# A two-layer spectral convolution: repeated operands written by the copies, a ring of three quarters for g, and an eighth weight buffer

## The chip, the cores and the metric

The kernel runs on the 8 cores of one Trainium2 chip, one image of the batch on each. Each core has TensorE (PE), VectorE (DVE), ScalarE (ACT), GpSimd (POOL) and the queue of SyncE (SP), which issues nearly all transfers. The cores exchange nothing but share the memory. The metric is the device time of the slowest core in microseconds.

## The reference

Two layers over `x` of shape (8, 256, 256, 64). Each normalises by groups of two channels, takes a 2D Fourier transform, multiplies some low modes by a 64 x 64 complex matrix each, and transforms back. Layer 0 has a 1x1 convolution and Silu besides.

```python
def _L0_conv_ref(X, W_res, b_res, fw0, fw1):
    res = X @ W_res + b_res
    X_ft = jnp.fft.rfft2(Xc, s=(r, r), norm='ortho')
    top = jnp.einsum('bixy,ioxy->boxy', X_ft[:, :, :modes, :modes], w0)
    bot = jnp.einsum('bixy,ioxy->boxy', X_ft[:, :, r - modes:, :modes], w1)
    ...
    return jax.nn.silu(Xo + res)

def _L1_conv_ref(X, kernel_re, kernel_im):
    Xf = jnp.fft.rfftn(X, axes=(-3, -2), norm='forward')
    Yf = Yf.at[:, :M0F, :M1].set(jnp.einsum('xyij,bxyj->bxyi', kernel[:M0F, :M1], Xf[:, :M0F, :M1]))
    Yf = Yf.at[:, -M0B:, :M1].set(jnp.einsum('xyij,bxyj->bxyi', kernel[-M0B:, :M1], Xf[:, -M0B:, :M1]))
    return jnp.fft.irfftn(Yf, axes=(-3, -2), s=(s1, s2), norm='forward')

x = x + _L0_conv_ref(_gn(x), L0_conv_W_res, L0_conv_b_res, L0_conv_fw0, L0_conv_fw1)
x = x + _L1_conv_ref(_gn(x), L1_conv_kernel_re, L1_conv_kernel_im)
```

Here `modes` is 16, `M0F` and `M0B` are 16 and `M1` is 17.

## The kernel before, in words

The whole image of a core (16 MB) stays in `k_x`. Each engine runs three stages in the order in which they are written; there is no planner. What is said below of an order is the order of the code.

**Stage 1, `forward0`.** `x` arrives in 16 loads, TensorE transforms along rows (L188) and columns (L284), and six weight blocks of layer 0 are loaded.

**Mix (`Mix`).** One step for each `ky` (16 in layer 0, 17 in layer 1) with one block of weights of 1 MB, 36 TensorE records (L570). Four steps make a set; ScalarE copies a set's sums as a rounded high part `yh` (L618), VectorE makes the low part `yl` (L649), and `select` (L546) sorts both into the banks. `Mix.sync` loads a new block as soon as the step that used its slot has been counted in `mixed`. After the last set, `keep` copies the sorted sums into `y` (L598 on VectorE, L620 on ScalarE, four copies each). In layer 1 it does so in two pieces, channels 0 to 3 and then 4 to 63.

**Columns.** The inverse transform wants, for each channel, the 34 columns of `y` three times side by side (102 columns) as TensorE's stationary operand. POOL writes these repeats from `y` into a ring of four blocks of four channels (L673).

**Stage 2, `pixels0`, the inverse bank.** `Inverse` makes `g`, the column-inverse, bank by bank: TensorE (L732) into one of four PSUM banks, ScalarE a high part into `g_hi`, a ring of two (L741), VectorE the sum into `g` (L755). The image's 256 columns are four quarters of eight tiles each. A narrow bank is 8 channels by one quarter (64 columns), 8 matmuls; a wide one is 4 channels by two quarters, 4 matmuls. `g` holds two quarters. The first 16 banks are wide and are made ahead of the tiles; the others are narrow, eight in tiles 8 to 15 and eight in tiles 16 to 23, as `ahead(n)` says.

**Stage 2, the tiles.** For each of 32 tiles of 8 columns, TensorE does the residual (L860, 16 records, from `xt`, a ring of three that SP loads at L828), then two row matmuls (L769); ScalarE does Silu in place (L908), VectorE adds into `x` (L950). There are two z slots, so residual n waits for add n-2. SP loads xt n when tile n-3's rows are done; between them it loads the first weights of layer 1. In tiles 24 to 31 and behind them, units of the forward transform of layer 1 are laid in between (L188, L197, L892, L899, L930, L939).

**Stage 3, `pixels1`.** After the second mix, 32 steps: two column matmuls (L1004), the high part by ScalarE (L1030), the sum by VectorE for each third bank (L1057), else by POOL (L1050) from a raw copy (L1029), two row matmuls (L1018), VectorE's add into `x` (L1067), and the store. TensorE runs three banks of columns ahead.

## Time and profile before

| | us |
|---|---|
| median of three timed runs | 380.1 (378.87 to 380.68) |
| the profiled execution, its own time | 378.12 |
| its span, slowest core (core 5) | 376.3 |
| spans of the eight cores | 367.3 to 376.3 |
| PE busy | 310.5 (83%) |
| DVE busy | 188.4 (50%) |
| ACT busy | 174.9 (46%) |
| POOL busy | 90.4 (24%) |
| transferred | 86.40 MB, mean 230 GB/s |

A busy share is an average over stages with different limits. A line such as `L732 PE MATMUL k_banks<-k_inv_w,p_ring` names the kernel's line, the engine, the operation and output<-inputs; the x behind it is the count, and the bracket at the end says how long the engine was idle ahead of it and who ended that. PEclk is the granted clock of TensorE in tenths of full speed.

### The profile page before, as it was taken

To read this page: it belongs to the slowest core of one execution; us is meant where nothing else is said; L and a number is where in the kernel's file an instruction comes from. 1 tells how busy PE (TensorE), PEld (TensorE's weight loads), DVE (VectorE), ACT (ScalarE), POOL (GpSimd) and SP (SyncE) were. 2 spreads that over 40 slices of the span, in tenths; PEclk is the share of its full clock that TensorE was granted. 3 is DMA by queue.
4 is the path that set the end of the run, shared out by engine and by line. 5 is a ranking of instruction groups with operands and counts; after the bars stand their busy time and mean duration, and the time that the engine had idled before them with its cause. 6 is when DMAs were issued, how large, how long until landed. Compare 5 with 4: busy or idle time off the path is not lost. (4 is left out here: it accounts for less than half of the span.)

```text
span 376.3 us, 7566 instructions; the slowest of 8 cores (367.3 to 376.3 us)
## 1 busy us (share of the span) xinstructions
PE 310.5 (83%) x3048; PEld 227.0 (60%) x3048; DVE 188.4 (50%) x426; ACT 174.9 (46%) x327; POOL 90.4 (24%) x106
## 2 busy tenths in 40 slices
...
PEclk9999999986795857999999999999998666555665
...
GB/s 195 319 350 330 348 343 347 306 322 313 319 328 20 2 37 309 211 175 178 170 169 168 280 224 169 71 268 0 2 16 327 320 308 154 96 332 358 347 356 297
DMA packets 17774, 86.40 MB, mean 230 GB/s; under 512 B 2432, under 2 KB 3148, under 8 KB 11468
## 3 DMA queue, kind: packets, MB, share of 16 engines
...
q10 hardware_dynamic: 1036, 0.71, 0.8%
...
q14 instruction: 10, 0.08, 0.1%
...
## 5 line engine op out<-in xcount | busy, mean ns | idle before, releaser
L188 PE MATMUL k_banks<-k_x,k_rows_h 128*64 128x512 f32 x256 | 63.8, 620 | 20.8 <-DMA k_x<-in_x 20.8
L860 PE MATMUL k_banks<-k_wscaled,p_xt 128*128 128x128 f32 x512 | 68.0, 290 | 1.7 <-DVE k_x L950 1.5
L860 PEld LDWEIGHTS k_banks<-k_wscaled,p_xt 128*128 128x128 f32 x512 | 64.1, 203 | 5.0 <-DVE k_x L950 3.6
L673 POOL CAST p_ring<-p_y 102x408 fp32r<-102x408 f32 x48 | 41.0, 900 | 87.7 <-DVE p_y L598 49.5
L950 DVE TENSOR_TENSOR k_x<-k_x,k_banks 128x1024 f32<-128x1024 f32 x32 | 39.0, 1221 | 45.4 <-ACT k_banks L908 45.4
L908 ACT ACTIVATE k_banks<-k_banks 128x1024 f32<-128x1024 f32 x32 | 32.2, 1009 | 43.4 <-PE k_banks L769 43.4
L188 PEld LDWEIGHTS k_banks<-k_x,k_rows_h 128*64 128x64 f32 x256 | 16.0, 139 | 49.0 <-issue 31.4
L440 ACT ACTIVATE first_squares<-k_x 128x1024 bf16<-128x1024 f32 x32 | 33.5, 1049 | 18.6 <-DMA k_x<-in_x 18.6
L1067 DVE TENSOR_TENSOR k_x<-k_x,k_banks 128x1024 f32<-128x1024 f32 x32 | 37.9, 1214 | 4.1 <-PE k_banks L1018 4.1
L1018 PE MATMUL k_banks<-p_g,k_inv_h 102*128 102x512 f32 x64 | 33.6, 624 | 4.1 <-DVE k_x L1067 2.6
L455 DVE COPY w_rows<-k_banks 128x512 f32<-128x512 f32 x16 | 11.1, 691 | 44.4 <-PE k_banks L188 44.4
L1050 POOL TENSOR_TENSOR p_g<-p_raw,p_hi 102x512 fp32r<-102x512 f32 x21 | 26.8, 1282 | 6.1 <-ACT p_hi L1030 5.8
L673 POOL CAST p_repeats<-p_y 102x408 fp32r<-102x408 f32 x16 | 14.4, 906 | 50.3 <-DVE p_y L598 50.3
L732 PEld LDWEIGHTS k_banks<-k_inv_w,p_ring 102*102 102x102 f32 x192 | 22.8, 186 | 4.2 <-DVE p_g L755 2.1
L769 PE MATMUL k_banks<-p_g,k_inv_h 102*128 102x512 f32 x64 | 23.9, 460 | 1.5 <-DVE p_g L755 1.5
L732 PE MATMUL k_banks<-k_inv_w,p_ring 102*102 102x64 f32 (+1 forms) x192 | 23.6, 271 | 1.3 <-DVE p_g L755 1.1
L755 DVE TENSOR_TENSOR p_g<-k_banks,p_g_hi 102x512 fp32r<-102x512 f32 x32 | 21.2, 685 | 6.9 <-ACT p_g_hi L741 6.8
L741 ACT ACTIVATE p_g_hi<-k_banks,k_lo 102x512 fp32r<-102x512 f32 x32 | 21.1, 686 | 6.4 <-PE k_banks L732 4.8
L570 PE MATMUL k_banks<-w_ring,m_xw 128*32 128x128 f32 (+2 forms) x432 | 17.0, 306 | 8.2 <-issue 6.2
L1030 ACT ACTIVATE p_hi<-k_banks,k_lo 102x512 fp32r<-102x512 f32 x32 | 21.8, 688 | 2.8 <-PE k_banks L1004 2.0
L570 PE MATMUL k_banks<-f_g_w,m_xw_xw 128*32 128x128 f32 (+2 forms) x360 | 16.5, 321 | 7.6 <-issue 6.1
L1004 PEld LDWEIGHTS k_banks<-k_inv_w,p_repeats 102*102 102x102 f32 x64 | 16.6, 267 | 8.0 <-POOL p_repeats L673 2.2
...
## 6 DMA issues: line engine op xcount, KB each, us to landing
...
w_ring<-in_w SPq DMA_DIRECT2D x12, 1024.0 KB, 24.4
...
```

What stands on the lines that cost most here:

```text
L188: mm = self.nc.tensor.matmul(self.pd(n)[RP * a:RP * (a + 1)], self.k["rows_h"][:, j * RP:(j + 1) * RP], src(a, j), start=(j == 0), stop=(j ...
L440: nc.scalar.activation(squares[:, g % 2], x[:, CG * g:CG * (g + 1)].rearrange("p c j w -> p (c j w)"), ACT.Square, accum_out=ss[:, 0, g:g ...
L570: mm = nc.tensor.matmul(self.sums(n)[QUADRANT * g:QUADRANT * g + rows, first * C:(first + len(modes)) * C], self.xw[at][:, sign, kx * PAIR ...
L673: self.nc.gpsimd.tensor_copy(to, src.broadcast_to(to.shape)).then_inc(self.repeated, 1)
L732: mm = self.nc.tensor.matmul(self.ps[0:SPLITS * IR, m % self.BANKS, i * n:(i + 1) * n], self.columns.stationary(at + i), self.tab[:, q * Q ...
L769: return self.nc.tensor.matmul(z, self.k["inv_h"][:, j * P:(j + 1) * P], self.g[:, q % 2 * QT + i], start=False, stop=True, skip_group_che ...
L860: nc.tensor.matmul(by_column[:, :, 2 * i:2 * i + 2], xt[:, slot(n), (i * J + j) * P:(i * J + j + 1) * P], k["wscaled"][:].rearrange("p (o ...
L908: nc.scalar.activation(here, here, ACT.Silu).then_inc(silu, 1)
L950: nc.vector.tensor_tensor(here, here, z[:, n % 2].rearrange("p j (c w) -> p j c w", w=WB), ALU.add).then_inc(added, 1)
L1018: mm = nc.tensor.matmul(z[:, m % 2, j], k["inv_h"][:, j * P:(j + 1) * P], g[:, m % RING], start=True, stop=True, skip_group_check=True)
L1050: nc.gpsimd.tensor_tensor(g[:, m % RING], raw[:, m % RING], hi[:, m % RING].bitcast(F32), ALU.add).then_inc(done_p, 1)
L1067: nc.vector.tensor_tensor(here, here, z[:, n % 2].rearrange("p j (c w) -> p c j w", w=W), ALU.add).then_inc(added, 1)
```

## The change

1. `keep` writes `y` in its repeated form itself: for each channel, three times 34 columns. TensorE reads the stationary operand out of `y`. POOL's repeats and their ring are gone. In stage 3 the second piece is copied behind the first bank's high part (ScalarE) and sum (VectorE).
2. `g` becomes a ring of three quarters: `g03` for quarters 0 and 3, `g12` for quarters 1 and 2. Eight narrow banks of quarter 0 are made ahead of the tiles, sixteen wide ones of quarters 1 and 2 in tiles 0 to 7, eight narrow ones of quarter 3 in tiles 8 to 15. Residual 1 stands between banks 3 and 4. The high part is written straight into `g` and summed in place.
3. `yh` and `yl` become rings of two; a high part waits (`selected`) until its place was sorted.
4. Layer 1's weights have eight slots in a new layout. The first four are loaded at tiles 19, 21, 27 and 29, three after the last tile, the eighth when the column transforms are done. The table `cols_w1` is loaded between xt 16 and xt 17, and SP waits there for all inverse banks (`all_done`), since the table's place was `y`'s.
5. ScalarE does a Silu on one element ahead of the first mix.

```diff
-        self.y = y[:].rearrange("p (r c) -> p r c", c=C)
+        self.y = y[:].rearrange("q (c s r) -> q c s r", c=C, s=SPLITS)
...
-                of = parts[rows, n, 0:to.shape[1] * C].rearrange("p (k c) -> p k c", c=C)
+                of = parts[rows, n % self.PY, 0:to.shape[1] * C].rearrange("p (k c) -> p k c", c=C)
...
-        if n == self.sets - 1:
-            mm.then_inc(self.turned, 1)
+        mm.then_inc(self.turned if n == self.sets - 1 else self.selected, 1)
...
-            src = self.region(g, ab).rearrange("p (k c) -> p k c", c=C)[:, :, first:last]
-            to = self.y[:, ab * KX + KGROUP[g]:ab * KX + KGROUP[g + 1], first:last]
-            if (first, last) == (0, C):
-                to, src = to.rearrange("p k c -> p (k c)"), src.rearrange("p k c -> p (k c)")
-            copy(to, src).then_inc(kept, 1)
+            src = self.region(g, ab).rearrange("p (s k c) -> p c s k", s=1, c=C)[:, first:last]
+            to = self.y[:, first:last, :, ab * KX + KGROUP[g]:ab * KX + KGROUP[g + 1]]
+            copy(to, src.broadcast_to(to.shape)).then_inc(kept, 1)
...
-                nc.scalar.activation(self.yh[:, n], self.sums(n), ACT.Copy).then_inc(self.high, 1)
-        for piece in range(len(self.pieces)):
-            self.keep(act, piece, self.ACT_KEEPS, lambda to, src: nc.scalar.activation(to, src, ACT.Copy), self.kept_a)
+                if n >= self.PY:
+                    act.wait_ge(self.selected, n - self.PY + 1)
+                nc.scalar.activation(self.yh[:, n % self.PY], self.sums(n), ACT.Copy).then_inc(self.high, 1)
+
+    def keep_scalar(self, act, piece):
+        self.keep(act, piece, self.ACT_KEEPS, lambda to, src: self.nc.scalar.activation(to, src, ACT.Copy), self.kept_a)
...
+    BUFS = 3
+    XT = 3
+
+    PARTS = ((0, 1, GB), (1, 2, 2 * GB), (3, 1, GB))
+    FIRST, TOTAL = GB, GB * QUARTERS
...
+        self.g = t.sb("g12", [SPLITS * IR, 2 * QT, C, WB], F32R)
+        self.xt = t.sb("xt", [P, self.XT, J * PAIRS * P])
+        self.g0 = t.sb("g03", [SPLITS * IR, QT, C, WB], F32R)
+        self.y = t.sb("y", [YR, C * SPLITS * IR], F32R)
...
+        for q, wide, count in self.PARTS:
+            if m < count:
+                n = GC // wide
+                return q, wide, m * n, n
+            m -= count
+
+    def banks_for(self, q):
+
+        return sum(count for first, _, count in self.PARTS if first <= q)
+
+    def free(self, eng, m, pixels):
+
+        q, _, first, _ = self.place_of(m)
+        if q >= self.BUFS and first == 0:
+            eng.wait_ge(pixels, QT * (q - self.BUFS + 1))
...
+    def buffer(self, q):
+
+        b = q % self.BUFS
+        return self.g[:, (b - 1) * QT:] if b else self.g0[:]
...
+        self.free(act, m, pixels)
         act.wait_ge(self.summed, m + 1)
-        if m >= self.HIGHS:
-            act.wait_ge(self.done, m - self.HIGHS + 1)
-        self.nc.scalar.activation(self.hi[:, m % self.HIGHS], self.ps[0:SPLITS * IR, m % self.BANKS], ACT.Copy,
-                                  scale=self.k["lo"][0:SPLITS * IR, 1:2]).then_inc(self.high, 1)
+        self.nc.scalar.activation(self.to(m), self.sums(m), ACT.Copy, scale=self.k["lo"][0:SPLITS * IR, 1:2]).then_inc(self.high, 1)
...
+        self.nc.vector.tensor_tensor(self.to(m), self.sums(m), self.to(m).bitcast(F32), ALU.add).then_inc(self.done, 1)
...
     q, i = divmod(n, QT)
-    bounds = [0] + [b + 2 for b in range(GB - 1)] + [GB]
-    return [GB * (q + 1) + b for b in range(bounds[i], bounds[i + 1])] if Inverse.WIDE <= q + 1 < QUARTERS else []
+    first, count = {0: (GB, 2 * GB), 1: (3 * GB, GB)}.get(q, (0, 0))
+    lead = 2 if q == 0 else 0
+    per = count // QT
+    return range(first + (min(count, per * i + lead) if i else 0), first + min(count, per * (i + 1) + lead))
+
+
+def stationary(y, c):
+
+    return y[:, c * SPLITS * IR:(c + 1) * SPLITS * IR]
...
+    W1_AT = {2 * QT + 3: 0, 2 * QT + 5: 1, 3 * QT + 3: 2, 3 * QT + 5: 3}
...
-            if n == XT:
-                sync.wait_ge(mix.turned, 1)
-                weights.load(sync, 0)
-            if n == XT + 2:
+            if n == 2 * QT:
+                G.all_done(sync)
                 sync.dma_start(cols_w1, d["cols_w1"]).then_inc(cols_in, 16)
-            if n in (FIRST_UNIT + 3, FIRST_UNIT + 5):
-                weights.load(sync, 1 + (n - FIRST_UNIT - 3) // 2)
-        sync.wait_ge(pixels, TILES - 2)
-        G.all_done(sync)
-        weights.load(sync, 3)
+            if n in W1_AT:
+                weights.load(sync, W1_AT[n])
         sync.wait_ge(pixels, TILES)
-        for r in range(4, weights.early):
+        for r in range(len(W1_AT), weights.early):
...
         residual(0)
-        pe.wait_ge(mix.kept_a, 1)
-        pe.wait_ge(mix.kept_d, 1)
+        mix.wait_kept(pe, 0)
+        for m in range(G.BANKS):
+            G.tensor(pe, m)
         residual(1)
-        for m in range(G.FIRST):
+        for m in range(G.BANKS, G.FIRST):
             G.tensor(pe, m)
         for n in range(TILES):
...
+        act.wait_ge(spectrum0.tables_split, spectrum0.tables)
+        nc.scalar.activation(k["warm"][:], k["pixels"][:, 0:1], ACT.Silu)
         mix.scalar(act)
+        mix.keep_scalar(act, 0)
...
-        mix.wait_kept(pool, 0)
-        G.gpsimd(pool)
...
-            pe.wait_ge(columns_of_y.repeated, m * GCW // Columns.BLOCK + 1)
+            if m in (0, mix.PY):
+                mix.wait_kept(pe, m > 0)
             if m >= PG and by_dve[m - PG]:
                 split_done(pe, m - PG)
             elif m >= PG:
                 pe.wait_ge(high, m - PG + 1)
             for i in range(GCW):
-                mm = nc.tensor.matmul(sums(m)[:, i * W:(i + 1) * W], columns_of_y.stationary(m * GCW + i), k["inv_w"][:],
+                mm = nc.tensor.matmul(sums(m)[:, i * W:(i + 1) * W], stationary(y, m * GCW + i), k["inv_w"][:],
...
+        mix.keep_vector(dve, 0)
         for m in range(BANKS + LEAD):
+            if m == 1:
+                mix.keep_vector(dve, 1)
...
+    SETS = [P, Mix.PY, KSLOTS * C]
...
-        with Tiles(nc, "f1_g") as p:
-            of_xt, of_g = p.sb("w_xt", [P, 2, S]), p.sb("w", [P, 4, S])
...
+        with Tiles(nc, "w1") as p:
+            ring1 = p.sb("ring", [P, 7, S])
+            spec1, u0, u1 = p.sb("spec", [P, spec_size(L1)]), p.sb("u0", [P, FR, C]), p.sb("u1", [P, FR, C])
...
+            of_u = p.sb("w", [P, 1, S])
...
-        weights1 = Weights(t, "w1", slots(spare) + g_slots[:2] + xt_slots[::-1] + g_slots[2:], d["w1"], 7)
+        weights0 = Weights(t, "w0", slots(ring0[:, 4:6], ring0[:, 0:4], late0), d["w0"], 6)
+        weights1 = Weights(t, "w1", slots(ring1, of_u), d["w1"], ring1.shape[1])
```

SP in the tiles before: `p0_xt` are the loads of the tiles, `f1_cols` is the table, the others are weights of layer 1.

```order
L828 DMA p0_xt<-in_xt 128x1024 x4
L475 DMA f1_w<-in_w1 128x2048
L828 DMA p0_xt<-in_xt 128x1024 x2
L833 DMA f1_cols<-in_cols_w1 128x272
L828 DMA p0_xt<-in_xt 128x1024 x22
L475 DMA f1_g_w<-in_w1 128x2048
```

And SP there now, with what each waits for.

```order
L814 DMA p0_xt<-in_xt 128x1024 [waits c_pixels] x14
L817 DMA w1_cols<-in_cols_w1 128x272 [waits k_g0_done]
L814 DMA p0_xt<-in_xt 128x1024 [waits c_pixels] x3
L475 DMA w1_ring<-in_w1 128x2048
L814 DMA p0_xt<-in_xt 128x1024 [waits c_pixels] x2
L475 DMA w1_ring<-in_w1 128x2048
```

The table load stands behind xt 16 (the last of the 14) and not behind xt 5, with a wait for the inverse banks ahead of it; the first weight load moves from xt 3 to xt 19.

TensorE from the end of the first mix to tile 4 before (L860 residual, L732 inverse banks, L769 rows).

```order
L860 MATMUL k_banks<-k_wscaled,p0_xt 128x64x2 x16
L732 MATMUL k_banks<-k_inv_w,p0_ring 102x128 x64
L769 MATMUL k_banks<-p0_g,k_inv_h 128x512 x4
L860 MATMUL k_banks<-k_wscaled,p0_xt 128x64x2 x8
L769 MATMUL k_banks<-p0_g,k_inv_h 128x512 x2
L860 MATMUL k_banks<-k_wscaled,p0_xt 128x64x2 x8
L769 MATMUL k_banks<-p0_g,k_inv_h 128x512 x2
```

The same now (L841 residual, L720 inverse banks, L747 rows).

```order
L841 MATMUL k_banks<-k_wscaled,p_xt 128x64x2 x8
L720 MATMUL k_banks<-k_inv_w,p_y 102x64 x32
L841 MATMUL k_banks<-k_wscaled,p_xt 128x64x2 x8
L720 MATMUL k_banks<-k_inv_w,p_y 102x64 x32
L747 MATMUL k_banks<-p_g,k_inv_h 128x512 x2
L720 MATMUL k_banks<-k_inv_w,p_y 102x128 x16
L747 MATMUL k_banks<-p_g,k_inv_h 128x512 x2
L720 MATMUL k_banks<-k_inv_w,p_y 102x128 x8
L841 MATMUL k_banks<-k_wscaled,p_xt 128x64x2 x8
L747 MATMUL k_banks<-p_g,k_inv_h 128x512 x2
```

Ahead of the first rows stand 64 narrow matmuls and not 64 wide ones, that is half the banks; 24 wide ones (six banks) now stand between the rows of tile 0 and the residual of tile 2.

VectorE at the start of stage 3 before (L598 copies into `y`, L1057 sum, L1067 add).

```order
L598 CAST p_y<-k_banks 102x5x4
L598 CAST p_y<-k_banks 102x4x4 x3
L598 CAST p_y<-k_banks 102x5x60
L598 CAST p_y<-k_banks 102x4x60 x3
L1057 TENSOR_TENSOR p_g<-k_banks,p_hi 102x512
L1067 TENSOR_TENSOR k_x<-k_x,k_banks 128x1024
```

And now (L595 copies, L1034 sum, L1047 add).

```order
L595 CAST p_y<-k_banks 102x12x5
L595 CAST p_y<-k_banks 102x12x4 x3
L1034 TENSOR_TENSOR p_g<-k_banks,p_hi 102x512
L595 CAST p_y<-k_banks 102x180x5
L595 CAST p_y<-k_banks 102x180x4 x3
L1047 TENSOR_TENSOR k_x<-k_x,k_banks 128x1024
```

The large copies are three times as long and stand behind the first sum.

## Rows read from the trace of the kernel before

**Rows 1.** The page: the span; TensorE's granted clock in 40 slices of 9.4 us.

```profile
span 376.3 us, 7566 instructions; the slowest of 8 cores (367.3 to 376.3 us)
...
PEclk9999999986795857999999999999998666555665
```

**Rows 2.** The chain that ended last: start us, us, what; the second mix.

```profile
286.50 4.24 issue
...
297.00 18.84 DMA f_g_w<-in_w
...
315.88 1.56 PE k_banks L570 x28
```

**Rows 3.** The timeline, first mix's end to tile 2: start us, us, engine, line.

```profile
118.01 5.78 PE L860 MATMUL k_banks<-k_wscaled,p_xt 128*128 128x128 f32 x32
118.14 1.48 DVE L598 CAST p_y<-k_banks 102x320 fp32r<-102x320 f32 x4 [1.16 <-PE k_banks L546]
...
123.55 1.66 PE L732 MATMUL k_banks<-k_inv_w,p_ring 102*102 102x128 f32 x16
...
136.96 2.07 PE L769 MATMUL k_banks<-p_g,k_inv_h 102*128 102x512 f32 x4 [1.50 <-DVE p_g L755]
...
143.97 1.20 PE L769 MATMUL k_banks<-p_g,k_inv_h 102*128 102x512 f32 x2
```

**Rows 4.** The timeline: rows of tiles 3, 8, 16, 24; and around tile 15.

```profile
147.17 0.70 PE L769 MATMUL k_banks<-p_g,k_inv_h 102*128 102x512 f32 x2
...
159.17 0.71 PE L769 MATMUL k_banks<-p_g,k_inv_h 102*128 102x512 f32 x2
...
180.78 0.68 DVE L755 TENSOR_TENSOR p_g<-k_banks,p_g_hi 102x512 fp32r<-102x512 f32 x1
...
181.39 1.95 PE L860 MATMUL k_banks<-k_wscaled,p_xt 128*128 128x128 f32 x16
...
183.10 0.71 PE L769 MATMUL k_banks<-p_g,k_inv_h 102*128 102x512 f32 x2
...
207.03 0.71 PE L769 MATMUL k_banks<-p_g,k_inv_h 102*128 102x512 f32 x2
```

**Rows 5.** Windows of 2 us: length, PE busy (records), PEclk, DMA share, GB/s.

```profile
122.00:124.00 2.00, 2.00 (x21) 0.97 0.03 8
...
290.00:292.00 2.00, 1.26 (x25) 0.50 1.01 315
...
296.00:298.00 2.00, 1.29 (x33) 0.95 1.00 320
```

**Rows 6.** The tile `xt`: from a load's issue to its landing, 32 loads.

```profile
DMA to landing us min/median/max: 3.1/3.8/17.7
```

**Rows 7.** Groups by line: ns min/median/max, first to last start; then two with busy us and mean ns.

```profile
L598 DVE CAST p_y<-k_banks x12: 164/396/492, 118.1 to 320.7; 102x256 fp32r<-102x256 f32 x3, 102x16 fp32r<-102x16 f32 x3, 102x240 fp32r<-102x240 f32 x3, 102x320 fp32r<-102x320 f32 x1
L620 ACT ACTIVATE p_y<-k_banks x12: 177/392/444, 118.1 to 320.4; 102x256 fp32r<-102x256 f32 x3, 102x16 fp32r<-102x16 f32 x3, 102x240 fp32r<-102x240 f32 x3, 102x320 fp32r<-102x320 f32 x1
L930 DVE COPY f_y_u<-k_banks x16: 606/614/637, 215.5 to 263.2; 128x264 f32<-128x264 f32 x16
L606 ACT ACTIVATE m_xw<-w_spec,k_st x16: 391/411/415, 75.8 to 103.0; 128x68 f32<-128x68 f32 x16
L950 DVE TENSOR_TENSOR k_x<-k_x,k_banks 128x1024 f32<-128x1024 f32 x32 | 39.0, 1221 | 45.4 <-ACT k_banks L908 45.4
L908 ACT ACTIVATE k_banks<-k_banks 128x1024 f32<-128x1024 f32 x32 | 32.2, 1009 | 43.4 <-PE k_banks L769 43.4
```

**Rows 8.** The timeline: end of the second mix and start of stage 3.

```profile
306.85 2.13 PE L570 MATMUL k_banks<-f_g_w,m_xw_xw 128*32 128x128 f32 x36 [0.41 <-DMA f_g_w<-in_w]
...
320.78 1.18 PE L1004 MATMUL k_banks<-k_inv_w,p_repeats 102*102 102x256 f32 x4 [1.54 <-POOL p_repeats L673]
...
324.30 1.22 DVE L1067 TENSOR_TENSOR k_x<-k_x,k_banks 128x1024 f32<-128x1024 f32 x1 [1.31 <-PE k_banks L1018]
...
331.41 2.34 DVE L1067 TENSOR_TENSOR k_x<-k_x,k_banks 128x1024 f32<-128x1024 f32 x2
```

More of the change, by code:

```diff
@@ L648, in vector @@
                 dve.wait_ge(self.high, n + 1)
-                nc.vector.scalar_tensor_tensor(out=self.yl[:, n], in0=self.yh[:, n].bitcast(F32), scalar=-1.0, in1=self.sums(n),
+                nc.vector.scalar_tensor_tensor(out=self.yl[:, n % self.PY], in0=self.yh[:, n % self.PY].bitcast(F32), scalar=-1.0, in1=self.sums(n),
                                                op0=ALU.mult, op1=ALU.add).then_inc(self.low, 1)
-        for piece in range(len(self.pieces)):
-            self.keep(dve, piece, self.DVE_KEEPS, nc.vector.tensor_copy, self.kept_d)
@@ L724, in tensor, with to, sums @@
+    def to(self, m):
+        q, wide, first, channels = self.place_of(m)
+        return self.buffer(q)[:, 0:wide * QT, first:first + channels].rearrange("r i c w -> r c i w")
+    def buffer(self, q):
+        b = q % self.BUFS
+        return self.g[:, (b - 1) * QT:] if b else self.g0[:]
+    def sums(self, m):
+        wide = self.place_of(m)[1]
+        return self.ps[0:SPLITS * IR, m % self.BANKS].rearrange("r (c i w) -> r c i w", i=wide * QT, w=WB)
     def tensor(self, pe, m):
@@ L726, in tensor @@
             pe.wait_ge(self.done, m - self.BANKS + 1)
-        pe.wait_ge(self.columns.repeated, self.blocks_before(m + 1))
         q, wide, first, channels = self.place_of(m)
         n = wide * QW
-        at = self.blocks_before(m) * Columns.BLOCK
         for i in range(channels):
-            mm = self.nc.tensor.matmul(self.ps[0:SPLITS * IR, m % self.BANKS, i * n:(i + 1) * n], self.columns.stationary(at + i),
+            mm = self.nc.tensor.matmul(self.ps[0:SPLITS * IR, m % self.BANKS, i * n:(i + 1) * n], stationary(self.y, first + i),
@@ L744, in vector @@
     def vector(self, dve, m, pixels):
-        q, wide, first, channels = self.place_of(m)
-        if q >= 2 and first == 0:
-            dve.wait_ge(pixels, QT * (q - 1))
+        self.free(dve, m, pixels)
         dve.wait_ge(self.high, m + 1)
-        def by_channel(sums):
-            return sums.rearrange("r (c i w) -> r c i w", i=wide * QT, w=WB)
-        to = self.g[:, q % 2 * QT:(q % 2 + wide) * QT, first:first + channels].rearrange("r i c w -> r c i w")
-        self.nc.vector.tensor_tensor(to, by_channel(self.ps[0:SPLITS * IR, m % self.BANKS]), by_channel(self.hi[:, m % self.HIGHS].bitcast(F32)),
-                                     ALU.add).then_inc(self.done, 1)
+        self.nc.vector.tensor_tensor(self.to(m), self.sums(m), self.to(m).bitcast(F32), ALU.add).then_inc(self.done, 1)
@@ L963, in pixels0, with pixels1 @@
     return Stage(sync, tensor, scalar, vector, gpsimd, spectrum)
-def pixels1(nc, t, k, x, y, repeats, g, hi, raw, out_dram, weights, spectrum1, norm1, banks, mix_args):
+def pixels1(nc, t, k, x, y, g, hi, raw, out_dram, weights, spectrum1, norm1, banks, mix_args):
     GCW = BANK // W
@@ L1023, in scalar @@
         mix.scalar(act)
+        mix.keep_scalar(act, 0)
         for m in range(BANKS):
+            if m == 1:
+                mix.keep_scalar(act, 1)
             act.wait_ge(summed, m + 1)
```

102 lines of the change are left out of this document (25 added, 77 removed).

## The prediction

> **What bounds the kernel now.** I read the page first: a span of 376.3 us, and a granted clock that is low in slices 14 and 15 (132 to 151 us) and again from slice 31 on [rows 1]. The profiled execution took 378.12 us, so 1.8 us lie around the span; the median of the three timed runs is 380.1, 2.0 above it. The sum is made on the profiled execution and then set on the median.
>
> The chain of waits shows what ends last late in the kernel: 18.84 us of it is one wait for second-layer weights, until 315.83; only then comes the last mixing step [rows 2]. So the second mix is bound by the DMA. After it the chain goes through the copies into `y`, POOL's repeats, and then TensorE and VectorE in turn.
>
> The timeline shows the two other places. Between the end of the first mix (118.1) and the first tile (136.96), TensorE works off two residuals, then makes 16 inverse banks in 13.4 us, waiting bank by bank for ScalarE and VectorE [rows 3]. In the tiles TensorE is full: 2.40 us a tile without an inverse bank (tiles 3 to 8, 147.17 to 159.17, five tiles in 12.0) and 2.99 with one narrow bank (159.17 to 183.10, eight tiles with eight banks) [rows 4].
>
> **The change part by part.**
>
> *Copies that write `y` three times over (first layer).* VectorE's four copies grow from 320 + 3 x 256 = 1088 elements to 3264. The slope of a copy is (492 - 164) / (320 - 16) = 1.08 ns an element on VectorE and (444 - 177) / 304 = 0.88 on ScalarE [rows 7]. VectorE: 1.48 us [rows 3] + 2176 x 1.08 ns = 3.83 us, so the copies end at 118.14 + 3.83 = 122.0 and not 119.6. The trace has no read that steps 256 bytes in PSUM, so this is bounded: nothing is gained below the contiguous slope, since no row of these engines has a lower one for such a copy; above stand VectorE's copies that write every element 256 bytes on (264 elements in 614 ns, (614 - 147) / 264 = 1.8 ns) and ScalarE's strided staging (68 elements in 411 ns, against 223 at the contiguous slope: 3.7 ns, a far end) [rows 7]. I take 1.08: the new writes are runs of four or five elements, and VectorE's add into `x`, written in runs of eight, takes 1.22 us [rows 7], as the contiguous one of the second layer does [rows 8]. The low end is the forecast, the others are a rival.
>
> The Trainium skill (SBUF — State Buffer, under "Door 1: The DMA port swizzle") says that an access pays when it reaches a new 16-byte line without a second hit there, and that PSUM's lines are 8 bytes; each read of the new copies is alone in its line. By that rule the copies would go as in the first rival below.
>
> *POOL's 64 repeats go.* TensorE waited for four of them in the first layer's start; the 48 of that layer are otherwise beside tiles. What is late next is the copy above. TensorE starts the first bank at 122.05, against 123.55 [rows 3].
>
> *Eight banks before the tiles instead of 16.* TensorE does four banks of 8 narrow matmuls, residual 1, four banks. A matmul of that kind costs 104 ns at full clock (16 in 1.66 us) [rows 3]. At the half clock residuals take 5.78 / 32 = 181 ns against 1.95 / 16 = 122 [rows 3, 4], a factor 1.48, so 154 ns. The granted clock reached full near 122 after a stretch of steady work [rows 5]; now there is a pause of 1.1 us before it (residual 0 ends at 120.9). I take four banks mostly at half clock 4.7, the residual 1.95, four banks 3.3, and the last bank's high part and sum 1.6: tile 0 at 133.6, **3.4 us earlier**.
>
> *Sixteen wide banks inside tiles 0 to 7.* Four are queued behind tile 0's Silu on ScalarE and behind tile 0's add on VectorE, two more behind tile 1's; the next residual waits for add 1. ScalarE: Silu 1.01 [rows 7], four high parts at about 0.64 (estimated from the slope and a start cost), Silu 1.0, then VectorE's add 1.2 and TensorE's residual: 7.6 us from tile 0 to tile 2, against 7.0 now [rows 3]. So tile 2 at 141.2, against 143.97. Then a tile costs TensorE 2.24 (16 residual passes at 0.122 less some overlap, 1.8, and rows 0.45) plus two wide banks of four matmuls at 115 ns, 0.92: 3.15 us, six times 18.9. TensorE is idle for 2 to 3 us in that ramp, and in the same place of the kernel before, where it waited for banks, the clock went to half (slice 14) [rows 1]; I add 1.0 for it. Tile 8 at 161.1, against 159.17: **the gain is gone and 1.9 us are lost**. Before, these tiles held no bank. Tiles 8 to 16 hold eight narrow banks in both kernels: no difference.
>
> *Tiles 16 to 24 hold no bank any more*: 8 x 2.40 = 19.2, against 207.03 - 183.10 = 23.9 [rows 4], a gain of 4.7. But the SP queue now waits, between the loads of xt 16 and xt 17, for the last inverse bank, which is made at tile 15. By the pattern of such a tile [rows 4] (a period behind rows 14) VectorE's sum ends at 180.78 + 0.68 = 181.46. The table load takes 0.43 of the queue, so xt 17 goes out at 181.95 on this scale. It lands 3.1 to 3.8 us later [rows 6]: 185.0 to 185.75. Residual 17 wants it at 181.39 [rows 4]. So TensorE **stands still for 3.7 to 4.4 us, I take 4.0**; behind the waiting residual stand rows 17 and all later tiles. After an idle of 4.24 us in the second mix the clock was at half from 290 and back at 296 [rows 2, 5]: at 1.48 times the cost, over 4 to 5 us of work, 1.5 more. Both z slots are free by then, 0.3 back. Two weight loads of 1 MB come at tiles 19 and 21, with xt loads two tiles ahead; they fit and cost nothing. Tiles 16 to 24: 19.2 + 5.2 = 24.4, **0.5 lost**. Tile 24 is 2.4 us late in all, and nothing behind it up to the second mix changes: the other four early weights still wait for late tiles and land before the mix.
>
> *Silu's table load moved ahead*: it stood at 136.2 beside a wait, so nothing; without that cover about 1.3 us. *Ring of two for `yh`/`yl`*: its wait is on a selection that is a set old, hidden by the mixing steps between; were it not, a selection's 32 matmuls a set, by my estimate 1.2 us.
>
> *Eighth weight buffer.* Its load goes out when the column transforms are done, while the DMA is idle, so nine loads and not ten stand behind mixing step 0. Weights 13 to 16 were taken at 306.85 and 315.88: 9.03 / 3 = 3.0 us a load [rows 2, 8]. If TensorE stays at half clock there, only its own waits go (0.41 ahead of step 13 [rows 8], and those ahead of the last two steps), which I put at 1.7 together; steady work should raise the clock. I take **2.8 gained**.
>
> *Copies in the second layer.* The first piece (204 elements, 0.53 us) releases TensorE directly: first columns 319.95 against 320.78. The second (3060 elements, 3.6 us) now stands on VectorE behind the first sum: 322.15 to 325.75; on ScalarE 3.0. Columns 2 and 3 and rows 0 queue behind it on TensorE, so rows 0 go at 326.65 and the first add at 327.9, against 324.30 [rows 8]. The adds then go back to back (1.17 each, 0.6 a sum): the fifth at 333.9, against 331.41 [rows 8]. **2.5 lost**, and VectorE sets the pace from there as before.
>
> Sum: 2.4 - 2.8 + 2.5 = +2.1 us; 380.2 on the profiled execution, **382.2 on the median**.
>
> **The rivals.**
>
> 1. *Strided PSUM reads cost.* At 1.7 ns an element, VectorE's copies take 2.0 us more in the first layer and 1.9 in the second, all on the path: 386.1. For it: the 1.8 ns row. Against: there it is the write that steps. ScalarE at 3.7 ns would give 12 us a time, which I hold unlikely.
> 2. *The clock holds.* No half-clock stretch in the ramp or after the stall: 2.5 less, 379.7. For it: TensorE is busier ahead of tile 0 than before.
> 3. *The first layer wins (not slower).* One mechanism: xt 17 is not late. If the last bank's sum were known to SP at the time rows 15 end, or the load landed in under 2 us, TensorE would not wait, and the 4.7 us of emptied tiles would stay: 382.2 - 4.0 - 1.5 = 376.7; with half of rival 2, 375.5. It decides where the landing is before 181.4 on the scale above, 2.3 us sooner than the shortest landing allows after VectorE's sum; so it needs the wait to cost less than the order of the queue says.
> 4. *The eighth buffer brings nothing*, since instruction waits of TensorE (4.24 us, 'issue') and not the DMA end last: 385.0. Against: the 18.84 us.
>
> **How the numbers follow.** Forecast 0.42 (380 to 385 by itself), rival 1 0.17, rival 2 0.20, rival 3 0.13, rival 4 0.08. The range 376 to 388 leaves out the low end of rival 3 and rival 1 beyond 1.9 ns an element. A measurement of this kernel can tell about 0.5% (1.9 us) from no change. Slower by more: most of the forecast, rivals 1 and 4: 0.53. Within: rival 2 and the forecast's lower part: 0.27. Faster: rival 3 and a little of 2: 0.20.
>
> **What would show it.** In the changed profile: VectorE's copies into `y` at 1.19 and 0.97 us, 3.8 together; rows 0 about 15.5 us after the copies begin, not 19; tiles 2 to 8 at 3.1; at the 18th residual a DMA wait of 4 us on TensorE and half clock behind it; tiles 18 to 24 otherwise at 2.4; the DMA wait of the second mix 3 us shorter; first columns of the second layer 0.7 us after the copies begin and the third bank of columns 6.5 us after. The forecast is wrong if residual 17 doesn't wait, or if a copy of 960 elements takes over 1.5 us.

## The result and the profile after

The changed kernel takes 387.6 us (median, 386.2 to 389.1), the kernel before 379.5 (378.0 to 380.7) on the same chip: ratio 1.0235, 95% interval 1.0202 to 1.0269. It is 8.1 us slower; the forecast was 2.1 slower. In some executions (two of g1_together_filler took 395 and 399 us) the cores of one half of the chip, 0 to 3 or 4 to 7, are over 1% slower at a lower granted clock; the ratios leave these out, and the one profile of this kind is that of e4_seven_slots. All lines of the changed kernel below are of core 7, the slowest, unless another core is named. First its page, against [rows 1]:

```profile
span 386.2 us, 7414 instructions; the slowest of 8 cores (374.8 to 386.2 us)
...
PE   0776788897478989999496999999979566489892
...
PEclk9999999968866559999869999999998897576855
```

The span is 9.9 us longer. Two places differ from before at a glance: slice 19 of TensorE (183 to 193 us, slices counted from 0) is only 4 tenths busy with the clock down behind it, and the clock is low in slices 11 to 14 (106 to 145 us). The timeline of TensorE (start us, us, engine, line, tiles, count, idle before it and what ended it) from the first mix to tile 2 answers [rows 3]:

```profile
118.45 3.38 PE L841 MATMUL k_banks<-k_wscaled,p_xt 128*128 128x128 f32 x16
122.50 3.70 PE L720 MATMUL k_banks<-k_inv_w,p_y 102*102 102x64 f32 x32 [0.67 <-DVE p_y L595]
126.01 3.76 PE L841 MATMUL k_banks<-k_wscaled,p_xt 128*128 128x128 f32 x16
129.42 5.77 PE L720 MATMUL k_banks<-k_inv_w,p_y 102*102 102x64 f32 x32
136.70 1.22 PE L747 MATMUL k_banks<-p_g,k_inv_h 102*128 102x512 f32 x2 [1.51 <-DVE p_g L734]
137.72 2.91 PE L720 MATMUL k_banks<-k_inv_w,p_y 102*102 102x128 f32 x16
140.42 1.17 PE L747 MATMUL k_banks<-p_g,k_inv_h 102*128 102x512 f32 x2
...
145.64 0.71 PE L747 MATMUL k_banks<-p_g,k_inv_h 102*128 102x512 f32 x2
```

A residual (L841, 16 matmuls) takes 3.8 us here and 2.0 at full clock, the four banks (L720, 32 matmuls) 5.8. Between 136.70 and 145.64 TensorE waits for nothing over 0.2 us; it is slow. Further on, tiles 16 to 24, against [rows 4]:

```profile
186.80 0.71 PE L747 MATMUL k_banks<-p_g,k_inv_h 102*128 102x512 f32 x2
193.62 3.75 PE L841 MATMUL k_banks<-k_wscaled,p_xt 128*128 128x128 f32 x16 [6.11 <-DMA p_xt<-in_xt]
...
198.02 2.79 PE L841 MATMUL k_banks<-k_wscaled,p_xt 128*128 128x128 f32 x16
...
206.49 2.02 PE L841 MATMUL k_banks<-k_wscaled,p_xt 128*128 128x128 f32 x16 [0.33 <-DMA p_xt<-in_xt]
...
211.82 2.02 PE L841 MATMUL k_banks<-k_wscaled,p_xt 128*128 128x128 f32 x16 [2.83 <-DMA p_xt<-in_xt]
...
218.48 0.70 PE L747 MATMUL k_banks<-p_g,k_inv_h 102*128 102x512 f32 x2
```

Residual 17 stands still for 6.11 us, then runs at half clock; residuals 21 and 22 wait again. The SP queue of the same stretch says what was asked for when (start us, us, queue, line, load, count):

```profile
187.44 0.33 SPq L817 DMA_DIRECT2D w_cols<-in_cols_w  x1
187.82 1.37 SPq L814 DMA_DIRECT2D p_xt<-in_xt  x3
189.23 1.42 SPq L475 DMA_DIRECT2D w_ring<-in_w  x1
198.25 3.39 SPq L814 DMA_DIRECT2D p_xt<-in_xt  x2
201.69 0.43 SPq L475 DMA_DIRECT2D w_ring<-in_w  x1
```

and the windows of 2 us (length, PE busy, PEclk, DMA share, GB/s) what the DMA did:

```profile
188.00:190.00 2.00, 0.00 (x0) 0.89 0.15 5
190.00:192.00 2.00, 0.00 (x0) 0.50 0.80 275
...
206.00:208.00 2.00, 1.67 (x14) 1.00 1.00 389
208.00:210.00 2.00, 0.99 (x7) 1.00 0.96 377
```

Table, three xt and a 1 MB weight go out within 3.2 us, after a pause of the DMA; xt 17 is used 5.8 us after its issue. That differs between the cores: from issue to use it is 3.4 to 3.9 us on cores 0, 2, 4 and 6 (stalls of 3.7 to 4.1) and 5.1 to 5.8 on cores 1, 3, 5 and 7 (stalls of 5.4 to 6.2), and these four have the longest spans. The second weight goes out at 201.69, and while it and the next xt fill the DMA (share 1.00, 389 GB/s) residuals 21 and 22 wait. Last, the start of stage 3 on VectorE, against [rows 8]:

```profile
327.86 0.56 DVE L595 CAST p_y<-k_banks 102x60 fp32r<-102x60 f32 x4 [1.16 <-PE k_banks L546]
330.05 0.69 DVE L1034 TENSOR_TENSOR p_g<-k_banks,p_hi 102x512 fp32r<-102x512 f32 x1 [1.63 <-ACT p_hi L1017]
330.66 3.53 DVE L595 CAST p_y<-k_banks 102x900 fp32r<-102x900 f32 x4
336.37 1.22 DVE L1047 TENSOR_TENSOR k_x<-k_x,k_banks 128x1024 f32<-128x1024 f32 x1 [2.19 <-PE k_banks L1002]
```

One profile per kernel with eight cores gives eight readings of each stretch. The table has their medians, in us, read from each core's timeline: A from the start of the copies into `y` to tile 0's rows; B tiles 0 to 2; C 2 to 8; D 16 to 24; E the second mix up to its copies; F from these to the first add into `x`; G from the first add to the end of the core's span. Tiles 8 to 16 (23.9) and the stretch from tile 24 to the second mix (69.4) are the same in all of them.

| kernel | A | B | C | D | E | F | G |
|---|---|---|---|---|---|---|---|
| before | 17.7 | 7.0 | 15.4 | 23.9 | 42.3 | 5.0 | 52.1 |
| after | 16.4 | 9.2 | 17.2 | 29.7 | 38.3 | 8.3 | 51.7 |
| e1_cols_late | 16.4 | 9.2 | 17.2 | 24.4 | 39.3 | 8.5 | 52.3 |
| e2_weights_late | 16.4 | 9.2 | 17.2 | 26.6 | 39.1 | 8.5 | 52.5 |
| e3_both_late | 16.4 | 9.1 | 17.2 | 20.1 | 38.8 | 8.4 | 52.6 |
| e4_seven_slots | 16.4 | 9.1 | 17.2 | 30.0 | 41.8 | 8.5 | 51.5 |
| f1_residual_split | 17.2 | 9.4 | 17.5 | 19.8 | 38.2 | 8.2 | 52.1 |
| f2_filler | 13.3 | 9.2 | 17.2 | 19.9 | 38.1 | 8.2 | 52.4 |
| f3_copies_together | 16.4 | 9.2 | 17.2 | 19.9 | 38.2 | 6.3 | 52.7 |
| f4_wait_alone | 16.4 | 9.3 | 17.2 | 30.0 | 38.5 | 8.3 | 51.9 |
| g1_together_filler | 13.1 | 9.3 | 17.2 | 20.2 | 38.4 | 6.3 | 52.2 |
| g2_every_fourth | 13.4 | 9.2 | 17.2 | 20.0 | 38.7 | 6.3 | 52.2 |
| g3_filler_split | 16.5 | 8.2 | 17.2 | 19.8 | 38.5 | 6.3 | 52.0 |
| h1_half_stores | 13.1 | 9.1 | 17.2 | 19.6 | 38.6 | 6.3 | 45.2 |

After against before: -1.3, +2.2, +1.8, +5.8, -4.0, +3.3, -0.4, in sum +7.4; the medians of the span differ by 6.9 (380.8 and 373.9), since medians do not add up exactly. So the question of the experiments is D, and then A, B and F.

### The profile page after: what moved, and what is told of

Its sections match the earlier page's. It is cut to its first block and busy times, and to the rows that moved or that the text cites. A ratio compares the mean times of both kernels' runs of the same rounds, so it can differ in the third digit from the quotient of the medians.

```text
span 386.2 us, 7414 instructions; the slowest of 8 cores (374.8 to 386.2 us)
## 1 busy us (share of the span) xinstructions
PE 307.8 (80%) x3048; PEld 227.2 (59%) x3048; DVE 192.6 (50%) x426; ACT 179.5 (46%) x328; POOL 36.0 (9%) x42
## 5 line engine op out<-in xcount | busy, mean ns | idle before, releaser
L841 PE MATMUL k_banks<-k_wscaled,p_xt 128*128 128x128 f32 x512 | 70.9, 297 | 9.5 <-DMA p_xt<-in_xt 9.3
L841 PEld LDWEIGHTS k_banks<-k_wscaled,p_xt 128*128 128x128 f32 x512 | 66.8, 210 | 13.0 <-issue 7.3
L934 DVE TENSOR_TENSOR k_x<-k_x,k_banks 128x1024 f32<-128x1024 f32 x32 | 39.1, 1221 | 52.2 <-ACT k_banks L893 52.2
L1047 DVE TENSOR_TENSOR k_x<-k_x,k_banks 128x1024 f32<-128x1024 f32 x32 | 37.6, 1213 | 3.7 <-PE k_banks L1002 3.7
L1002 PE MATMUL k_banks<-p_g,k_inv_h 102*128 102x512 f32 x64 | 31.5, 587 | 5.0 <-DVE k_x L1047 4.4
L197 PEld LDWEIGHTS k_banks<-k_ident,w_rows 128*128 128x128 f32 x128 | 13.4, 140 | 25.1 <-issue 24.3
L720 PEld LDWEIGHTS k_banks<-k_inv_w,p_y 102*102 102x102 f32 x192 | 25.2, 211 | 2.7 <-ACT p_y L620 0.8
L734 DVE TENSOR_TENSOR p_g<-k_banks,p_g 102x512 fp32r<-102x512 f32 x32 | 21.1, 684 | 8.8 <-ACT p_g L728 8.7
L747 PE MATMUL k_banks<-p_g,k_inv_h 102*128 102x512 f32 x64 | 24.3, 462 | 1.5 <-DVE p_g L734 1.5
L720 PE MATMUL k_banks<-k_inv_w,p_y 102*102 102x64 f32 (+1 forms) x192 | 24.7, 288 | 0.7 <-DVE p_y L595 0.7
L728 ACT ACTIVATE p_g<-k_banks,k_lo 102x512 fp32r<-102x512 f32 x32 | 21.0, 688 | 8.3 <-PE k_banks L720 8.2
L569 PE MATMUL k_banks<-w_ring,m_xw_xw 128*32 128x128 f32 (+2 forms) x540 | 19.7, 293 | 4.3 <-issue 2.3
L988 PEld LDWEIGHTS k_banks<-k_inv_w,p_y 102*102 102x102 f32 x64 | 15.3, 247 | 11.1 <-issue 4.9
L569 PEld LDWEIGHTS k_banks<-w_ring,m_xw 128*32 128x32 f32 (+1 forms) x432 | 15.7, 131 | 10.2 <-issue 9.4
```

Source lines behind the costliest of these rows:

```text
L569: mm = nc.tensor.matmul(self.sums(n)[QUADRANT * g:QUADRANT * g + rows, first * C:(first + len(modes)) * C], self.xw[at][:, sign, kx * PAIR ...
L720: mm = self.nc.tensor.matmul(self.ps[0:SPLITS * IR, m % self.BANKS, i * n:(i + 1) * n], stationary(self.y, first + i), self.tab[:, q * QW: ...
L747: return self.nc.tensor.matmul(z, self.k["inv_h"][:, j * P:(j + 1) * P], self.buffer(q)[:, i], start=False, stop=True, skip_group_check=True)
L841: nc.tensor.matmul(by_column[:, :, 2 * i:2 * i + 2], xt[:, slot(n), (i * J + j) * P:(i * J + j + 1) * P], k["wscaled"][:].rearrange("p (o ...
L934: nc.vector.tensor_tensor(here, here, z[:, n % 2].rearrange("p j (c w) -> p j c w", w=WB), ALU.add).then_inc(added, 1)
L988: mm = nc.tensor.matmul(sums(m)[:, i * W:(i + 1) * W], stationary(y, m * GCW + i), k["inv_w"][:], start=True, stop=True, skip_group_check= ...
```

## The experiments

Ratios are to the kernel before, timed beside each run on the same chip. The chips differ (before took 379.4, 377.3, 379.1 and 379.0 us beside the four groups of runs), so ratios are compared, not times.

### Tiles 16 to 24: which of the two late things

**e1_cols_late.** The table's load and the wait for the last inverse bank go from behind xt 16 to behind xt 24.

```
-            if n == 2 * QT:
+            if n == 3 * QT:
                 G.all_done(sync)
```

> Against the changed kernel (387.6). One edit: the table load and its wait for the last inverse bank stand behind xt 24, not behind xt 16. Theory A (the wait holds back xt 17 to 19, and its 6.1 us stall with the half clock behind it is most of the 7.8 us lost in tiles 16 to 24): residual 17 doesn't wait, tiles 16 to 24 take 31.7 - 6.1 - 1.5 = 24 us or less, 380 in all. The waits of residuals 21 and 22 (3.2 us) stay, since weight loads still stand at tiles 19 and 21. Theory B (the loads of the eight cores and the two weights share the DMA, and xt is late however it is queued): a wait of 4 us or more stays somewhere in tiles 17 to 24, 386. Theory C (a low clock, not the wait, is the loss): the time falls by the bare wait alone or less, 383 to 386, and the half clock of slices 19 and 20 stays.

Measured: ratio 1.0103 (1.0059 to 1.0147), 1.3% less than after. D is 24.4, residual 17 doesn't wait, and the first stall is gone on all cores. But in its place each core now waits 2.8 to 5.0 us in all in residuals 20 to 24, where the changed kernel had 1.6 to 3.2 behind its first stall: on core 1

```profile
195.85 2.02 PE L841 MATMUL k_banks<-k_wscaled,p_xt 128*128 128x128 f32 x16 [2.07 <-DMA p_xt<-in_xt]
...
203.53 2.02 PE L841 MATMUL k_banks<-k_wscaled,p_xt 128*128 128x128 f32 x16 [2.94 <-DMA p_xt<-in_xt]
```

So the first stall, in which TensorE falls behind its loads, hid part of the weights' cost. Theory C falls with the clock: slices 19 and 20 are at 9 tenths.

**e2_weights_late.** The wait stays, the weights go behind xt 25, 27, 29 and 31.

```
-    W1_AT = {2 * QT + 3: 0, 2 * QT + 5: 1, 3 * QT + 3: 2, 3 * QT + 5: 3}
+    W1_AT = {3 * QT + 1: 0, 3 * QT + 3: 1, 3 * QT + 5: 2, 3 * QT + 7: 3}
```

> Against the changed kernel (387.6). One edit: the four early weights are loaded behind xt 25, 27, 29 and 31, not behind 19, 21, 27 and 29; the wait behind xt 16 stays. Theory A: the 6.1 us at residual 17 stay; the waits of residuals 21 and 22 (3.2 us) go: 384.5. If a weight load beside xt's own loads is what makes xt 17 land 5.8 us after its issue and not 3.5 (its load is issued 1.4 us behind it), the first stall also shrinks by 2 us: 382.5. Theory B (the stall is queue order alone, weights take no part): 387 to 388.

Measured: 1.0153 (1.0098 to 1.0208), 0.8% less than after. D is 26.6. Of the second waits at most 1.3 us stay. The first stall stays at 4.1 to 5.7 us (3.7 to 6.2 in the changed kernel), so the weight load behind xt 17 to 19 is not what makes it long.

**e3_both_late.** Both edits.

> Against the changed kernel (387.6): both edits, the table behind xt 24 and the weights behind xt 25, 27, 29, 31. Theory A: no xt is late in tiles 16 to 24, they take 8 x 2.4 = 19.2 us and not 31.7; if nothing is given back later 375 to 376, faster than before (379.5). Rival: what goes out late is wanted early: the four weights land beside tiles 26 to 31 and the forward transforms, and where the ring is not full when the second mix starts its DMA wait (14.7 us) grows by up to 3 us: 378 to 379.

Measured: 0.9957 (0.9931 to 0.9984): 2.7% less than after and slightly faster than before. D is 20.1, near the 19.2 of tiles without banks. Alone the edits take 5.3 and 3.1 us out of D, together 9.6. The cost of the late weights was not seen: E is 38.8 against 38.3. On core 7 the tiles run on, and what is left of waits is below 1 us:

```profile
186.08 1.95 PE L841 MATMUL k_banks<-k_wscaled,p_xt 128*128 128x128 f32 x16
187.78 0.71 PE L747 MATMUL k_banks<-p_g,k_inv_h 102*128 102x512 f32 x2
188.59 2.05 PE L841 MATMUL k_banks<-k_wscaled,p_xt 128*128 128x128 f32 x16
...
204.42 2.02 PE L841 MATMUL k_banks<-k_wscaled,p_xt 128*128 128x128 f32 x16 [0.93 <-DMA p_xt<-in_xt]
```

**f4_wait_alone.** The changed kernel with the wait behind xt 16, but the table loaded behind xt 24.

```
             if n == 2 * QT:
                 G.all_done(sync)
+            if n == 3 * QT:
                 sync.dma_start(cols_w1, d["cols_w1"]).then_inc(cols_in, 16)
```

> Against the changed kernel (387.6). One edit: the wait for the last inverse bank stays behind xt 16, but the table (136 KB in small pieces) is loaded behind xt 24. Of the first stall (3.7 to 6.2 us, the table's load lands in 2.1 us on the cores with the short one and in 4.3 us on those with the long one). Theory H (the table's load in front of xt 17 makes the stall long): all cores stall 3.3 to 3.8 us, 386. Rival I (the DMA, idle for some us by then, takes 2.1 or 4.3 us to its first bytes whatever is asked first): both sizes stay, 0.4 us less for the issue, 387.

Measured: 1.0208 (1.0182 to 1.0235), within the uncertainty of after. The first stall is 3.3 to 3.6 us on three cores and 4.3 to 5.0 on five (median 4.4, from 4.8), and D is not shorter, since the waits behind it grew to as much as 3.5 us. So most of the first stall is the wait and not the table; beside the table's load the long ones were about a microsecond longer (5.4 to 6.2). Two groups of stalls are left without the table in front, as rival I has it, but closer together than in the changed kernel; what makes them is open.

### The second mix

**e4_seven_slots.** The changed kernel without the eighth buffer.

```
-        weights1 = Weights(t, "w1", slots(ring1, of_u), d["w1"], ring1.shape[1])
+        weights1 = Weights(t, "w1", slots(ring1), d["w1"], ring1.shape[1])
```

> Against the changed kernel (387.6): the ring of second-layer weights has its seven buffers and not the eighth. Theory A (the second mix is bound by the DMA, a load fewer behind its start is worth about a load's time, 2.9 us): 390.5, with the chain's DMA wait back at 18 to 19 us. Rival (the 2.9 us shorter mix comes from the cores' different arrival there, or from the clock): 387.6, mix unchanged at 40.6 us.

Measured: 1.0301 (1.0256 to 1.0346), E 41.8 and not 38.3. On cores 4 to 7 alone E is 41.1, against 38.3 on the same cores of the changed kernel. The chain's longest piece in it (core 1; start us, us, what), and the same in the changed kernel:

```profile
309.14 17.22 DMA w_ring<-in_w
```

```profile
305.03 14.66 DMA m_w<-in_w
```

The buffer is worth about 3 us, as forecast (2.8).

### Ahead of the tiles: the clock

**f1_residual_split.** On top of e3_both_late.

```
-        residual(1)
+        residual(1, range(PAIRS))
         for m in range(G.BANKS, G.FIRST):
             G.tensor(pe, m)
+        residual(1, range(PAIRS, J * PAIRS))
```

> On top of e3_both_late (377.7). One edit, in front of the tiles: the second half of residual 1 (8 of 16 matmuls) stands behind the eight inverse banks and not in the middle of them, so TensorE has work while the last bank's sum is made. Theory D (the pause of 1.2 us there, at 134 to 136, is what drops the granted clock from full to half through tiles 0 to 2, which take 9.2 us for it and not 7.6): the pause goes, tiles 0 to 2 take 7.6 to 8, 376. Rival E (the clock falls there by what TensorE did before, or by nothing of the program's order, and ScalarE and VectorE set tiles 0 to 2): less than 0.5 us changes, 377.7.

Measured: 0.9970 (0.9949 to 0.9991), no gain. The pause ahead of tile 0 is gone, and still most cores are at half clock through tile 2; A and B together are 1.1 us longer. Core 5 has no wait between 121 and 146; its clock falls in the first banks and then stays at half, as the window (length, PE busy, PEclk, DMA share, GB/s) shows for all from 122 to 146:

```profile
121.22 4.95 PE L720 MATMUL k_banks<-k_inv_w,p_y 102*102 102x64 f32 x32 [1.98 <-DVE p_y L595]
125.98 2.06 PE L841 MATMUL k_banks<-k_wscaled,p_xt 128*128 128x128 f32 x8
127.69 5.77 PE L720 MATMUL k_banks<-k_inv_w,p_y 102*102 102x64 f32 x32
133.28 2.06 PE L841 MATMUL k_banks<-k_wscaled,p_xt 128*128 128x128 f32 x8
134.98 1.21 PE L747 MATMUL k_banks<-p_g,k_inv_h 102*128 102x512 f32 x2
...
134.00:136.00 2.00, 2.00 (x10) 0.50 0.00 0
```

**f2_filler.** On top of e3_both_late. The second pass is the first half of residual 0, 8 matmuls, so about half of the cost that the expectation names.

```
         residual(0)
+        residual(0, range(PAIRS))
         mix.wait_kept(pe, 0)
```

> On top of e3_both_late (377.7). One edit: residual 0 is computed twice in a row (its second pass starts the sums anew, so nothing changes in them), which keeps TensorE busy through the wait for the copies into y. Cost: 1.95 us of TensorE at full clock, 2.9 at half, of which 0.7 to 1.4 lie in a wait that is there anyway. Theory D (a pause of 0.7 us takes the clock): full clock holds through the banks, which then take 3.3 us for four and not 4.7 to 5.8, net -1 us at tile 0. Rival E: the clock falls all the same a few us later, tile 0 is 1 to 2 us later, 379.

Measured: 0.9926 (0.9901 to 0.9950), A 13.3 and not 16.4: 3.1 us less with 8 matmuls more. On five of eight cores the full clock now holds through all eight banks, as on core 1; in e3_both_late it does on none. It falls at the pause ahead of tile 0. The whole kernel gained only 0.3% over e3_both_late, which is within the uncertainties: the time is that of the slowest core, and the three slowest (0, 3 and 5) are the three on which the clock fell in the banks all the same.

```profile
119.61 3.04 PE L720 MATMUL k_banks<-k_inv_w,p_y 102*102 102x64 f32 x32
122.48 2.03 PE L841 MATMUL k_banks<-k_wscaled,p_xt 128*128 128x128 f32 x16
124.27 3.07 PE L720 MATMUL k_banks<-k_inv_w,p_y 102*102 102x64 f32 x32
```

**g3_filler_split.** Filler, split and the copies of the next section.

> g1 with the edit of f1_residual_split: the second half of residual 1 behind the eight inverse banks, so TensorE has no pause over 0.5 us from the mix's end to tile 0. Theory D (pauses take the clock; the split alone showed nothing because the pause ahead of the banks had taken it already): full clock into tile 0 and tiles 0 to 2 in 6 to 7 us and not 9.2 on most cores, 2 us less than g1. Rival E (the clock falls at its own times under steady work): as g1 within 0.5 us.

Measured: 0.9813 (0.9762 to 0.9864), not to be told from g1_together_filler without the split (0.9827). Two cores (0 and 7) keep the full clock from the banks through tile 2, and B is 6.4 and 6.5 us there; on the others it fell at one time or another. On core 7 it held even over waits of 1.11 and 1.03 us:

```profile
119.60 3.04 PE L720 MATMUL k_banks<-k_inv_w,p_y 102*102 102x64 f32 x32 [1.11 <-DVE p_y L595]
...
131.61 1.17 PE L720 MATMUL k_banks<-k_inv_w,p_y 102*102 102x128 f32 x8 [1.03 <-DVE p_g L734]
```

But with the split A is 16.5 again and not 13.1: on five cores the clock fell in the banks, so what the filler gives back depends on what stands behind it. So neither theory D nor E holds whole: where the clock is full the ramp is 2.7 us shorter than at half, and a pause closed at the right place helps, but a pause alone doesn't decide, nor does steady work.

### Stage 3

**f3_copies_together.** On top of e3_both_late.

```
-            if m == 1:
+            if m == 0:
                 mix.keep_vector(dve, 1)
```

and the same on ScalarE.

> On top of e3_both_late (377.7). One edit in the second layer: ScalarE and VectorE make both pieces of the copies into y one behind the other, before the first bank's high part and sum. Theory F (VectorE's second piece stands behind a wait of 1.6 us for bank 0, and that wait is then work): the first add comes 6.9 us behind the start of the copies, not 8.5, and since VectorE sets the pace from there the end is 1.5 us earlier, 376.2. Rival G (ScalarE's 3.3 us of copies now stand ahead of bank 0's high part, so the first sum is late by as much as the wait saved): no change, 377.7.

Measured: 0.9907 (0.9884 to 0.9930), F 6.3 and not 8.4. On core 0:

```profile
309.91 4.01 DVE L595 CAST p_y<-k_banks 102x60 fp32r<-102x60 f32 x8 [0.71 <-PE k_banks L546]
314.20 0.69 DVE L1034 TENSOR_TENSOR p_g<-k_banks,p_hi 102x512 fp32r<-102x512 f32 x1 [0.28 <-ACT p_hi L1017]
316.21 1.22 DVE L1047 TENSOR_TENSOR k_x<-k_x,k_banks 128x1024 f32<-128x1024 f32 x1 [1.31 <-PE k_banks L1002]
```

VectorE's copies stand together, and the wait of 1.6 us ahead of the sum is 0.28. Rival G falls.

**g1_together_filler.** f2 and f3 together.

> e3_both_late with the edits of f2_filler (its second pass is 8 of the 16 matmuls of residual 0, the first half) and f3_copies_together. The two stand at places 180 us apart. If the gains add (0.9926 and 0.9907 against 0.9957): ratio 0.9876 to before, 4.7 us faster than before, about 373 where before takes 377.3. Rival: the second mix starts a microsecond earlier but ends with the DMA, so the filler's gain is given back there: 0.9907.

Measured: 0.9827 (0.9789 to 0.9864). The two gains add: their sum would be 0.9876, and the difference from it is within the uncertainties of the ratios. 1.7% faster than before, 4.0% than the changed kernel.

**g2_every_fourth.**

```
-    by_dve = [m % 3 == 0 for m in range(BANKS)]
+    by_dve = [m % 4 == 0 for m in range(BANKS)]
```

> g1 with one more edit in the second layer: VectorE sums every fourth bank and not every third, POOL the rest. Theory J (VectorE sets the pace from the first add on: 32 adds of 1.22 us and 11 sums of 0.68): three sums fewer, 2.0 us less than g1, ratio 0.9825. Rival K (POOL at 24 sums of 1.28 us with ScalarE's raw copies comes late at single banks): not faster than g1.

Measured: 0.9838 (0.9796 to 0.9880), nothing, and not for rival K's reason: VectorE is through earlier, but G is the same 52.2. The windows of core 4 name another (8 us each: length, VectorE busy, PEclk, DMA share, GB/s):

```profile
332.00:340.00 8.00, 7.71 (x8) 0.59 1.01 343
340.00:348.00 8.00, 7.70 (x9) 0.77 1.03 346
348.00:356.00 8.00, 8.00 (x9) 1.00 1.02 349
```

So does the time of the output's stores from issue to landing, on the same core:

```profile
DMA to landing us min/median/max: 2.7/5.8/8.1
```

The DMA is full at 346 GB/s. The output is 16.8 MB, so 48.5 us at that rate, and G is 52.

**h1_half_stores.** g2 without 15 of the 32 stores; these channels are computed and not written.

> g2_every_fourth (ratio 0.9838) with 17 of the 32 stores of the output; the other 15 pairs of channels are computed and not stored. Theory L (in stage 3 the stores of 16.8 MB at some 346 GB/s, 48.5 us, end last, which is why three sums fewer on VectorE gave nothing): the time between the last add and the end falls from 8.5 us to about 3, and the adds keep the pace of g2 or a little better: 5 to 6 us less, ratio 0.969. Rival K (VectorE and POOL set the pace and the stores follow): the end moves by less than 1.5 us, ratio 0.98.

Measured: 366.8 and 367.7 us against 379.0, so 0.969, from two runs only and without an interval (the median of all four runs is 368.5). G is 45.2 on the median core, and the last add ends 3.1 us before the end of the span, against 8.5 to 10.2 in g2_every_fourth. A store lands in 2.6 us:

```profile
DMA to landing us min/median/max: 2.6/2.6/4.8
```

With half the stores the adds end last. With all of them the stores do, and the start of the first add sets the end of the kernel. Theory L holds.

## Why the prediction was right and wrong

Right were the sign, and the range. The size was 6 us short on the median and 7.8 on the profiled executions. That the range held is in part luck, since 10.4 us of misses stood against 2.6 the other way. By its own steps, core 7 against the profiled core of before:

- *Copies into `y`.* Forecast 1.08 ns an element and 3.8 us. Measured 3.77 us for VectorE's four copies (960 elements at most) and 3.53 for the second layer's four (900 at most; forecast 3.6). Rival 1 falls. The Trainium skill's rule of lines (SBUF — State Buffer, under "Door 1: The DMA port swizzle") is not borne out by these reads: they step 256 bytes in PSUM and take the slope of contiguous ones, 1.08 ns an element.
- *Tile 0 3.4 us earlier.* From the end of the first mix it was 0.7 on core 7 and 1.3 on the median. The step was mis-sized: the copies were on time (122.3), and the first four banks took 3.70 us and not 4.7, but residual 1 and the other four banks ran at half clock, 3.76 and 5.77 us and not 1.95 and 3.3. The forecast had the clock rise there; in the filler run, where it stays full, A is 3.1 us shorter. The price of half clock was too low as well: the factor of 1.48 came from 32 matmuls (5.78 us, [rows 3]) of which the last ran at full clock [rows 5], while 16 matmuls wholly at half take 3.76 us, 1.93 times 1.95. "The clock holds" (rival 2) was the reverse of what happened.
- *Tiles 0 to 8, 5.3 us longer.* Measured 26.2 against 22.2, 4.0: 1.3 too much. Tiles 0 to 2 took 8.9 and not 7.6, but not by the engines' queue that the step counted: TensorE was busy at half clock. Tiles 2 to 8 took 2.87 each and not 3.15.
- *Tiles 16 to 24, 24.4 us, 0.5 lost.* **This step failed**: 31.7, 7.8 lost. The mechanism, xt 17 behind a wait for a bank that is made at tile 15, was right, and e1 shows it. Its terms were not. The stall was taken as 4.0 from landings of 3.1 to 3.8 us [rows 6]. Four cores had that, but on the other four, the slowest, it was 5.4 to 6.2 (6.1 on core 7, median of all 4.8). There five loads go out together after a pause of the DMA; the weight among them is not the reason (e2), the table is a small part (f4), and the rest stays open. Half clock behind it: 3.0 and not 1.5, since residual 17 took 3.75 us, residual 18 2.8 and rows 17 1.2. And "two weight loads fit and cost nothing" was wrong: 3.2 us of waits in residuals 21 and 22 (e2 takes them out and gains 0.8%). The two times from which the stall was worked out stood one tile too early, both: the row at 181.39 is the residual of tile 16, not 17, and the bank of tile 15 has its sum a period later than 181.46. The slips cancel: xt 17 went out 0.3 us behind the moment it was wanted; the forecast had 0.6.
- *Second mix, 2.8 gained.* 2.9 on core 7, 4.0 on the median; e4 gives 2.8 on cores 4 to 7. Rival 4 falls.
- *Stage 3, 2.5 lost.* The first add came 8.5 us behind the start of the copies (5.0 before; the forecast had 8.6), and the fifth was 2.5 late, as forecast. But "VectorE sets the pace from there" was wrong: the stores do (h1), so what counts is the first add, 3.3 us later on the median core.
- Rival 3, on the other side, needed xt 17 in time. e3 grants that and the weights too, and the kernel is then 0.4% faster than before: 3.8 of the 4.7 us of emptied tiles are there (D), and are eaten by B, C and F. The 2.3 us in this rival do not follow from the prediction's own times: a landing at 185.0 at the earliest is 3.6 behind 181.4.

Of the 7.8 us that the forecast missed, 7.3 lie in tiles 16 to 24, 2.7 between the copies and tile 0, and 0.4 ahead of the copies; 2.6 come back, nearly all of it in tiles 0 to 8 and stage 3.
